# Layer 0's weight product in plain fp32 instead of a three-term split

**Profile.** One profiled execution on the slowest core, in us unless ns is written; L12 is line 12 of the kernel. 1 busy time (PEld: TensorE's weight loads), 2 busy tenths in 40 slices (PEclk: granted clock), 3 DMA queues, 4 the chain that ended last, 5 costly groups with the idle time before them and its releaser, 6 DMA issues. The chain is left out here.

```text
span 2453.1 us, 32243 instructions
## 1 busy us (share of the span) xinstructions
PE 2287.4 (93%) x11024; PEld 1917.2 (78%) x11024; DVE 1893.4 (77%) x2899; ACT 1611.2 (66%) x2621; POOL 1097.6 (45%) x811
## 2 busy tenths in 40 slices
PE   0499999999999999999999999988999999999997
PEld 0388788788878878878878878866888888888886
DVE  3577777777767777687677777546999999999997
ACT  4557656646746755755846754436888888888884
POOL 0233333334333334244243243335767676676763
PEclk9999999999999999999999999998999999999998
DMA  9658957957956965975975971110222121212211
GB/s 198 125 123 192 209 131 186 225 128 173 222 133 153 230 145 138 235 163 133 229 170 138 216 175 44 69 54 35 65 65 76 55 78 53 78 53 78 60 54 52
DMA packets 170660, 315.18 MB, mean 128 GB/s; under 512 B 30464, under 2 KB 81152, under 8 KB 163328
## 3 DMA queue, kind: packets, MB, share of 16 engines
q1 hardware_dynamic: 165888, 296.34, 51.4%
q10 hardware_dynamic: 4608, 16.78, 1.8%
HBM read 262.68 MB, written 50.33 MB: 128 GB/s over the span
## 5 line engine op out<-in xcount | busy, mean ns | idle before, releaser
L922 PE MATMUL bank<-unit_hi,feat 128*128 128x512 f32 x2048 | 804.9, 393 | 30.4 <-DVE unit_lo L722 26.9
L540 ACT CAST unit_hi<-at 128x1024 fp32r<-128x1024 f32 x512 | 535.7, 1048 | 431.2 <-PE bank L924 430.1
L923 PE MATMUL bank<-unit_lo,feat 128*128 128x512 f32 x2048 | 800.8, 391 | 0.0
L924 PE MATMUL bank<-unit_hi,feat 128*128 128x512 f32 x2048 | 800.3, 391 | 0.0
L722 DVE TENSOR_TENSOR unit_lo<-at,unit_hi 128x1024 fp32r<-128x1024 f32 x368 | 472.7, 1290 | 287.6 <-ACT unit_hi L540 285.8
L643 POOL TENSOR_TENSOR unit_lo<-at,unit_hi 128x1024 fp32r<-128x1024 f32 x144 | 359.7, 2498 | 742.8 <-ACT unit_hi L540 742.8
L922 PEld LDWEIGHTS bank<-unit_hi,feat 128*128 128x128 f32 x2048 | 386.7, 189 | 118.3 <-DVE unit_lo L722 24.5
L924 PEld LDWEIGHTS bank<-unit_hi,feat 128*128 128x128 f32 x2048 | 386.6, 189 | 81.6
L923 PEld LDWEIGHTS bank<-unit_lo,feat 128*128 128x128 f32 x2048 | 386.9, 189 | 78.6
L1320 PE MATMUL bank<-w2s,s_hi 128*128 128x512 f32 x1024 | 364.5, 400 | 3.6 <-DVE out L1211 3.6
L1137 POOL TENSOR_TENSOR sum_sq<-sum_sq,sq 128x512 f32<-128x512 f32 x224 | 293.1, 1308 | 78.9 <-ACT sq L1103 38.6
(11 more groups left out here) (96 smaller groups left out, 3024.4 us busy)
## 6 DMA issues: line engine op xcount, KB each, us to landing
sum_rows<-adj SPq DMA_DIRECT2D x400, 256.0 KB, 5.0
third<-adj SPq DMA_DIRECT2D x148, 256.0 KB, 6.5
x_rows<-adj SPq DMA_DIRECT2D x148, 256.0 KB, 6.2
feat_x<-x SPq DMA_DIRECT2D x256, 64.0 KB, 5.0
third<-x SPq DMA_DIRECT2D x512, 32.0 KB, 3.8
x_scratch<-x SPq DMA_DIRECT2D x32, 512.0 KB, 6.2
agg_scratch<-agg_rows ACTq DMA_DIRECT2D x32, 512.0 KB, 6.5
agg_raw<-agg_scratch SPq DMA_DIRECT2D x32, 512.0 KB, 4.2
```

The costliest lines, as they stand in the source:

```text
L540: act.copy(ring_view(unit_hi, b, c, u), at_unit(c, u)).then_inc(hi_ready, 1)
L922: pe.matmul(out, f_hi, hi[:, tt, :], start=(t == 0), stop=False)
L923: pe.matmul(out, f_hi, lo[:, tt, :], start=False, stop=False)
L924: last = pe.matmul(out, f_lo, hi[:, tt, :], start=False, stop=(t == NT - 1))
```

**Timings so far.**

- time, median of 3 runs: 2453.89 us (2451.56 to 2456.81)
- profiled execution: 2454.93 us, span 2453.1 us
- TensorE busy (PE): 2287.4 us, 93% of the span
- VectorE busy (DVE): 1893.4 us, 77%
- ScalarE busy (ACT): 1611.2 us, 66%
- GpSimd busy (POOL): 1097.6 us, 45%
- granted TensorE clock, mean: 0.988

**Reference program.**

```python
# layer 0
d = (sum(adj, -1) + 1e-5) ** -0.5
n = d[..., :, None] * adj * d[..., None, :]
x = layernorm(x + einsum('bnm,bmo->bno', n, x @ W0) + bias0)
# layer 1
agg = eps * x + einsum('bnm,bmd->bnd', adj, x)
h = silu(rmsnorm(agg @ W1 + b1) * rms_weight)          # 1024 hidden units
x = layernorm(x + h @ W2 + b2)
# x (8, 2048, 256), adj (8, 2048, 2048), W0 (256, 256), W1 (256, 1024), all float32
```

**Patch.** The aggregate is no longer split. ScalarE copies it whole, as fp32, into one half of `agg_rows`, the halves alternating by chunk (chunks 4 to 7, which go to memory, did so already). VectorE's subtraction of the aggregate falls away, and so do the two instructions that split the weight at the start. `times_w` is two plain fp32 matmuls of 256 columns for each block of 128 nodes, 8 in all in place of 24. ScalarE's copy of a chunk waits for the product two chunks back in place of one.

```diff
--- before.py
+++ after.py
-        w0s = sb("w0s", [P, DK, 2, D], F32R)
+        w0s = sb("w0s", [P, DK, D])
-        w0_in = sum_rows[:, 0:DK * D].rearrange("p (k d) -> p k d", d=D)
...
         @block.sync
         def _(sp):
-            sp.dma_start(w0_in, g["w0"].rearrange("(k p) d -> p k d", p=P)).then_inc(consts_in, 16)
+            sp.dma_start(w0s[:, :, :], g["w0"].rearrange("(k p) d -> p k d", p=P)).then_inc(consts_in, 16)
...
-                if place_of(k, True) == SUM_PLACE and before is None:
-                    load_rows(0, k, True, (w0_ready, 1))
-                elif before is None:
+                if before is None:
                     load_rows(0, k, True)
...
         def _(act):
             def split_agg(b, c):
...
-                elif c <= NJ:
-                    act.wait_ge(y_ready, b * NT + TPC * c)
+                elif 2 <= c <= NJ + 1:
+                    act.wait_ge(y_ready, b * NT + TPC * (c - 1))
                 elif c > NJ + 1:
                     act.wait_ge(agg_stored[c % 2], (b * (NJ // 2) + (c - NJ) // 2 + 1) * 16)
                 for ob in range(DK):
-                    if c < NJ:
-                        last = act.copy(agg[:, 0, ob, :], agg_ps[c % 2][ob][:, :])
-                    else:
-                        last = act.copy(agg_rows[:, DK * (c % 2) + ob, :], agg_ps[c % 2][ob][:, :])
-                last.then_inc(agg_hi if c < NJ else agg_lo, 1)
+                    last = act.copy(agg_rows[:, DK * (c % 2) + ob, :], agg_ps[c % 2][ob][:, :])
+                last.then_inc(agg_kept, 1)
...
-            act.copy(w0s[:, :, 0, :], w0_in).then_inc(w0_hi, 1)
...
         def _(dve):
-            def split_agg(b, c):
-
-                if c >= NJ:
-                    return
-                dve.wait_ge(agg_hi, b * NJ + c + 1)
-                for ob in range(DK):
-                    last = dve.tensor_tensor(agg[:, 1, ob, :], agg_ps[c % 2][ob][:, :],
-                                             agg[:, 0, ob, :].bitcast(F32), ALU.subtract)
-                last.then_inc(agg_lo, 1)
-
-            dve.wait_ge(w0_hi, 1)
-            dve.tensor_tensor(w0s[:, :, 1, :], w0_in, w0s[:, :, 0, :].bitcast(F32), ALU.subtract)\
-                .then_inc(w0_ready, 1)
...
-                        if u == 2:
-                            split_agg(b, c - 1)
...
         def _(pe):
-            pe.wait_ge(w0_ready, 1)
+            pe.wait_ge(consts_in, 5 * 16)
...
                 def times_w(j):
-                    pe.wait_ge(agg_lo, b * CPB + j + 3)
+                    pe.wait_ge(agg_kept, b * CPB + j + 3)
...
                     for i in range(TPC):
                         cols = slice(i * P, (i + 1) * P)
                         for k in range(DK):
-                            for s in range(2):
-                                pe.matmul(y_ps[i][:, 0:D], agg[:, 0, k, cols], w0s[:, k, s, :],
-                                          start=(k == 0 and s == 0), stop=False)
-                            last = pe.matmul(y_ps[i][:, 0:D], agg[:, 1, k, cols], w0s[:, k, 0, :],
-                                             start=False, stop=(k == DK - 1))
+                            last = pe.matmul(y_ps[i][:, 0:D], agg_rows[:, DK * (j % 2) + k, cols], w0s[:, k, :],
+                                             start=(k == 0), stop=(k == DK - 1))
                         last.then_inc(y_ready, 1)
...
-                            pe.wait_ge(agg_lo, b * CPB + c + 1)
+                            pe.wait_ge(agg_kept, b * CPB + c + 1)
```

More of the change, by code:

```diff
@@ L213, in aggregate @@
         pool_consts = sem("pool_consts")
-        w0_hi = sem("w0_hi")
-        w0_ready = sem("w0_ready")
         act_summed = sem("act_summed")
@@ L228, in aggregate @@
         feat_lo = sem("feat_lo")
-        agg_hi = sem("agg_hi")
-        agg_lo = sem("agg_lo")
+        agg_kept = sem("agg_kept")
         w_in = sem("w_in")
@@ L554, in split_agg @@
                 for ob in range(DK):
-                    if c < NJ:
-                        last = act.copy(agg[:, 0, ob, :], agg_ps[c % 2][ob][:, :])
-                    else:
-                        last = act.copy(agg_rows[:, DK * (c % 2) + ob, :], agg_ps[c % 2][ob][:, :])
-                last.then_inc(agg_hi if c < NJ else agg_lo, 1)
+                    last = act.copy(agg_rows[:, DK * (c % 2) + ob, :], agg_ps[c % 2][ob][:, :])
+                last.then_inc(agg_kept, 1)
             def store_agg(b, c):
-                act.wait_ge(agg_lo, b * CPB + c + 3)
+                act.wait_ge(agg_kept, b * CPB + c + 3)
                 act.dma_start(agg_scratch[b * NJ + (c - NJ)],
@@ L686, in _ @@
             dve.sem_inc(summed, 1)
-            dve.sem_inc(agg_lo, 2)
+            dve.sem_inc(agg_kept, 2)
             def transpose_rows(b, k, first):
@@ L854, in body @@
                 if is_last:
-                    split_agg(b, CPB - 1)
                     return
                 for u in range(UPC):
-                    if u == 2:
-                        split_agg(b, CPB - 1)
                     unit(b + 1, CPB, u)
```

**Outcome.** The edit hardly moved the run time (+0.33%).

The changed kernel took 2461.88 us (median of 11 runs, 2457.74 to 2464.08) against 2453.89 us: a ratio of 1.0033, 95% interval 1.0025 to 1.0042, so 6 to 10 us slower. The forecast was 2462 us.

The account below looks back on a forecast made before the run. The prediction took TensorE to bound the aggregation, so the product's length and the wait ahead of it count. It summed 2453.9 + 18 (longer product) - 9.5 (removed wait) = about 2462 us, range 2452 to 2470.

Parts of the forecast that it names:

- The product costs 10 to 21 us more; I take 18.: Aggregation, TensorE: 16 fp32 passes take 3.2 to 3.6 us against 2.93 us; 32 products cost 18 us more.
- The wait ahead of chunk 3's product gives 9.5 us.: TensorE, once per graph: the 1.2 us wait for VectorE's subtraction goes, eight times, saving 9.5 us.
- VectorE's freed time is mostly slack, and its waits of 26.9 us stay.: Aggregation: VectorE's saved subtraction time is mostly slack; of TensorE's 26.9 us wait for unit splits, 7.9 is the start, rest stays.
- The other side: Whole kernel: passes cost only 10 us, wait gives 11, other 19 us of waiting halves; 2444 us; faster by over 0.2%: 0.13.

**Why the prediction was right.**

The main cause of the outcome: TensorE bounds the aggregation, and layer 0's weight product lies on its path with its whole length. As 8 plain fp32 matmuls (16 passes of 0.216 us) it takes 3.46 us, as 24 float32r matmuls 2.82 us, so 32 products cost 20.5 us more. Against this stands a wait that went away with VectorE's subtraction, 1.46 us once in each of eight graphs, 11.7 us. The difference, 8.8 us by the traces, was measured as 8.0 us (2453.89 to 2461.88). In stretches of one graph at full granted clock the changed kernel takes 191.32 us and the kernel before 190.21: 1.11 us more, where four products at 0.64 us less one wait of 1.46 us make 1.10.

- **"The product costs 10 to 21 us more; I take 18."** The place was right and the size a little low: 20.5 us by the traces. The 18 us stand for passes of 0.218 us against an old product of 2.93 us. The pass came out at 0.216 us; what was wrong is the old product, which held 0.11 us of refill behind its wait. Undisturbed it takes 2.82 us, and 32 times 0.11 is 3.5 us. That the pass was hit is in part luck: it was taken near the upper bound, the 0.22 us of a 512-column float32r matmul, and no reason is given. The row called nearest, four fp32 matmuls of 128 columns, gave 0.20 us, and that makes 32 x 0.27 = 9 us, not 10. This reading was short because it ended at the start of the next matmul, which is recorded before the last fp32 pass is over: the matmul behind that one comes 0.32 us later in place of 0.23 (in the changed kernel 0.42 us).

```profile
1668.17 0.48 PE L1294 MATMUL bank<-agg_in,w1s 128*128 128x512 f32 x1
1668.49 0.39 PE L1295 MATMUL bank<-agg_in,w1s 128*128 128x512 f32 x1
```

- **"The wait ahead of chunk 3's product gives 9.5 us."** Right in mechanism and low by 2 us: the row of the waits leaves out what the pipeline loses as it drains and refills, 0.27 us each time. With the subtraction taken away and the float32r products kept, the kernel took 2442.93 us, 10 us under the 2452.84 of the kernel before, measured with it. With the subtraction put back into the changed kernel, nothing reading its result, it took 2476.97 us, 15 us over the changed kernel. What counts is the wait and not VectorE's time: with every subtraction kept and one in each graph merely done ahead of a unit split, which cut the wait by 1.14 us, the kernel before took 2446.6 us, 6 us less. Stretches at half the granted clock blur these differences. With 0.20 us taken off for each 512-column matmul in them they are 11.9, 11.5 and 8.6 us, against 11.7, 11.7 and 9.1 us by the length of the wait. The errors of the two terms, +2.5 and -2.2 us, cancel by luck, so that the forecast of 2462 us is closer than its terms.
- **"VectorE's freed time is mostly slack, and its waits of 26.9 us stay."** Shown: VectorE is busy 55 us less, and TensorE's wait for its unit splits is 26.8 us.
- **The other side, "passes of 0.20 us and half of the remaining waits gone, 2444 us".** The passes took 0.216 us and the other waits stayed; of this side only the 11 us that it gave the wait with its refill came, measured as 11.7. Nor was the longer product seen to hide behind other work: run twice, it made the kernel 107 us longer (2569.24 us, one run), against 32 x 16 x 0.216 = 111 us. In graphs at full clock the twofold product makes 13.75 us, 0.215 us for each of 64 passes, 110 us for eight graphs. That the whole kernel shows 3 us less fits the clock: in the aggregation 26 of its 512-column matmuls ran at half clock and 39 in the changed kernel, at 0.20 us each.

A plain fp32 matmul of 256 columns costs 2 x 0.216 = 0.43 us here, a float32r one 0.1175 us (2.82/24), so one costs as much as 3.7 of the other, and replacing three by one loses. The Trainium skill says, in FP8 and Floating Point Precision, TensorE Precision Notes, that true fp32 takes four passes through the array; the trace comes near it in price, with 3.7 float32r matmuls, though it shows two records for a matmul, each 1.84 times as long as a float32r matmul of the same columns.

**What to carry to other kernels.**

Compare forms of a product by what one matmul of each costs in the trace and not by their count: on this chip one fp32 matmul stood against three float32r matmuls at 0.43 to 0.35 us. And look for what the removed form made wait: here over half of the longer product was paid back by one wait (11.7 of 20.5 us), and the order of two VectorE instructions removes most of that wait without the change (2446.6 us). Measure the length of a block up to the second matmul behind it, less one usual distance, and where nothing waits ahead of it. Its weight loads give the same only where the matmul ahead of the block takes as long as the block's last one: 3.46 us for the fp32 product, but 2.93 in place of 2.82 us for the float32r product, whose loads run from 126.18 to 129.11 us.

**What the runs showed of the hardware.**

TensorE's granted clock falls to half, 1.2 GHz, for 7 or 8 matmuls, once for 14, at some changes of graphs and not at others. In the kernel before with one VectorE subtraction done ahead of a unit split, a 1.95 us wait ends at 298.90 us, five matmuls start, and then seven follow at 0.43 us:

```profile
298.90 0.50 PE L924 MATMUL bank<-unit_hi,feat 128*128 128x512 f32 x1 [1.95 <-DVE unit_lo L722]
...
299.93 0.48 PE L925 MATMUL bank<-unit_lo,feat 128*128 128x512 f32 x1
300.21 0.63 PE L926 MATMUL bank<-unit_hi,feat 128*128 128x512 f32 x1
300.64 0.63 PE L924 MATMUL bank<-unit_hi,feat 128*128 128x512 f32 x1
```

The stretch's granted clock is 0.50 (columns: stretch and us, busy us and instructions of PE, PEld, DVE, ACT, POOL, then TensorE's granted clock, DMA share, GB/s):

```profile
300.20:302.70 2.50, 2.50 (x7) 1.99 (x6) 2.50 (x4) 0.89 (x3) 0.90 (x1) 0.50 0.45 89
```

In the kernel before, a wait of 2.02 us at the same change of graphs, ending at 300.25 us, is followed by matmuls at the full clock, 0.23 us apart. What decides between the two was not tried. Each such matmul costs 0.20 us, and the 14 to 42 of them between 280 and 1560 us are worth 3 to 8 us, as much as the change itself.
